# Norms with statistics taken ahead, two norms and the router's logits in one pass, and a rewritten binary FFN stage

## The chip, the cores and the metric

One core of a Trainium2 chip runs the whole program. The metric is device time in microseconds (us), median over runs; lower is better.

## The reference, cut to what matters

1250 nodes of 1024 features pass two layers, each of a graph attention, a mixer and an FFN, with residuals. The parts that the change touches are these (`x` is 1250 x 1024 throughout):

```python
s1 = x + elu(gat0(norm(x)))                 # agg0 ends here, kept in XR
a  = layernorm(ctx @ Wo + bo + xn, g1, be1) # o0, na
h  = gelu(a @ W1 + b1)                      # u0
m  = layernorm(h @ W2 + b2 + a, g2, be2)    # d0, nb
x2 = s1 + m                                 # nb
xt = layernorm(x2)                          # n1
logits = xt @ Wr + br                       # route, top 2 of 16 experts
...
bw1 = mean(abs(w1), 1) * sign(w1)           # last FFN: weights are binary
bw2 = mean(abs(w2), 1) * sign(w2)           # with one factor for each output
out = x3 + gelu(layernorm(x3) @ bw1.T + b1) @ bw2.T + b2
```

## The kernel before, in words

The program is a sequence of stages, each a block at whose end all engines meet. The nodes are ten tiles of 125 rows on the partitions; `tokC` (in the buffer bigC) holds the current rows, `featA` their transpose (features on partitions), `XR` and `XN` are copies in HBM. Order inside a stage is what each engine's program says; semaphores (`wait_ge`, `then_inc`) tie the engines. Weights stream through a ring of two slots (`load_slots`).

The stages in order: start, norm n0, h0, edges0, agg0 (L748), mix m0, output projection o0 (`phase_out`, L1233), norm na, up u0 (`phase_up`, L1316), down d0 (`phase_down`, L1353), norm nb, norm n1, `phase_route` (L1440), experts, norm n2, the second graph attention and mixer, output projection o1, and the last stage: norm n3, `phase_binarize`, up u1, down d1 into `out`.

- `phase_norm` (L375). First all statistics: per tile two bn_stats of 512 columns on VectorE (L467), then bn_aggr and a copy. Then a square root on ScalarE, a reciprocal, and per tile a pass of 1024 columns for subtract-and-scale (L513), one for the gain (L517), one for the offset (L518), in nb one more to add XR (L521), in n1 one more to keep the sum (L527). TensorE transposes the tile (L567) and ScalarE copies it from PSUM to featA (L554).
- `phase_out`: products of rounded high parts and rests (`three_products`, L577) in chunks of 256 output columns, ten tiles each, four PSUM banks in rotation. VectorE adds each to tokC (L1307) and, after the last tile of a chunk, adds the bias to the whole chunk (L1313).
- `phase_down`: the same in two chunks of 512 columns; evacuation L1433, bias of a chunk L1436.
- `phase_route`: loads Wr, TensorE forms the logits of all tiles (L1487), 8 matmuls of 16 columns a tile in float32, then VectorE selects experts from L1528 on. It also issues the loads of the first three experts.
- `phase_binarize` (L2590 is its TensorE block): 12 pieces of weights of 128 rows, two buffers. VectorE takes the sum of absolute values (L2579) and scales it (L2580), ScalarE the sign (L2570), VectorE forms w + (alpha*sign - w) in two passes (L2582, L2584), TensorE transposes it (L2597), VectorE copies it out (L2552).
- u1 multiplies in float32 (L1338), 12 outputs of 500 or 250 columns; ScalarE applies gelu (L1350). d1 splits h and the weights (ScalarE L1403, L1408; VectorE L1415, L1422) and forms three products; the output is stored in two halves of 2.5 MB.

## Time and profile before

| | us |
|---|---|
| median of 3 runs (3708.32 to 3713.29) | 3712.2 |
| the profiled execution's own time | 3712.91 |
| its span, first to last instruction | 3711.2 |
| TensorE busy / VectorE busy / ScalarE busy | 2926.9 / 1849.2 / 790.0 |

The profile lists busy time by engine over the span, groups of instructions by line and tile, what ended the idle time ahead of them, and windows with the clock that TensorE was granted (1.00 is 2.4 GHz, 0.50 is 1.2 GHz). TensorE is busy 79% of the span, but busy shares are averages over stages with different limits, and a matmul's end is modelled, so each stage is read by its own start and end.

### The profile page before, as it was taken

The numbers are of one execution on the slowest core, as the hardware profiler recorded it, in microseconds if no ns is written. First come the engines' busy times: TensorE is split into PE (matmuls) and PEld (weight loads), VectorE is DVE, ScalarE is ACT, GpSimd is POOL, SyncE is SP. The second block draws the span as 40 slices with busy tenths as digits, with TensorE's granted clock in tenths as the row PEclk, the third lists the DMA queues.
The fourth block names the chain that finished last, engine by engine and source line by source line (L and its number), as shares of the span: only waits on it lengthen the run. The fifth ranks groups of instructions, "written<-read, shape, count | busy, mean of one in ns | idle before, by whom it ended". The sixth has DMA issues, their size and how long they took to land. (4 is left out here: it accounts for less than half of the span.)

```text
span 3711.2 us, 52243 instructions
## 1 busy us (share of the span) xinstructions
PE 2926.9 (79%) x15844; PEld 2393.8 (65%) x15845; DVE 1849.2 (50%) x3192; ACT 790.0 (21%) x1430; POOL 489.0 (13%) x470
## 2 busy tenths in 40 slices
PE   2999899699998777069994638978888888679577
PEld 2865478588987645056662537867768777659545
DVE  4079941255445434832223447766566666352433
ACT  1110111222321021011221123333333333130111
POOL 0000000000000000000112034544344343000000
PEclk9999999899998879558997669999999999889778
DMA  4000012111114101134754243333233233541001
GB/s 145 27 23 0 1 40 57 37 37 38 35 48 139 45 12 56 57 128 160 280 199 129 77 91 99 95 83 91 76 81 88 72 87 82 146 95 35 23 23 61
DMA packets 208996, 287.30 MB, mean 77 GB/s; under 512 B 45158, under 2 KB 168787, under 8 KB 207769
## 3 DMA queue, kind: packets, MB, share of 16 engines
q1 hardware_dynamic: 149430, 194.42, 17.9%
q0 software_dynamic: 54320, 71.87, 7.2%
q10 hardware_dynamic: 5040, 18.35, 1.2%
q8 instruction: 119, 1.95, 0.2%
q14 instruction: 87, 0.71, 0.1%
HBM read 218.33 MB, written 64.60 MB: 76 GB/s over the span
## 5 line engine op out<-in xcount | busy, mean ns | idle before, releaser
L2151 POOL DMA_INDIRECT bigB<-XL,edge_ix x320 | 406.1, 1269 | 146.2 <-issue 73.1
L567 PE MATMUL banks<-ident,stage 125*128 125x125 f32 x400 | 85.0, 386 | 318.9 <-DVEq L529 310.2
L2191 PE MATMUL banks<-bigB,bigC 125*128 x960 | 264.5, 422 | 49.6 <-ACT bigC L2285 47.9
L577 PE MATMUL banks<-stage_r,featA_r 128*125 128x256 f32 x960 | 271.8, 283 | 21.4 <-DVE bigB_r L1297 13.1
L567 PEld LDWEIGHTS banks<-ident,stage 125*128 125x128 f32 x400 | 68.8, 203 | 335.3 <-issue 300.6
L1690 POOL DMA_INDIRECT featA<-XN,tok_i x35 | 33.0, 944 | 1904.5 <-POOLq L1473 1659.6
L577 PE MATMUL banks<-stage_r,bigB_r 128*125 128x256 f32 x960 | 272.1, 283 | 0.0
L2191 PEld LDWEIGHTS banks<-bigB,bigC 125*128 125x128 f32 x960 | 192.2, 205 | 101.1 <-issue 66.7
L577 PE MATMUL banks<-ring_r,featA_r 128*125 128x256 f32 (+1 forms) x800 | 246.0, 307 | 0.0
L740 PE MATMUL banks<-stage 125*125 125x500 f16 (+1 forms) x1068 | 221.8, 361 | 4.7 <-DVE stage L697 4.7
L577 PEld LDWEIGHTS banks<-stage_r,featA_r 128*125 128x125 f32 x960 | 180.6, 188 | 22.7 <-issue 22.7
L697 DVE TENSOR_SCALAR stage<-iota,more 125x1250 f16<-125x1250 f16 x356 | 194.4, 546 | 0.0
L740 PEld LDWEIGHTS banks<-stage 125*125 125x125 f16 x1068 | 123.4, 139 | 102.8 <-DVE stage L697 69.0
L577 PEld LDWEIGHTS banks<-stage_r,bigB_r 128*125 128x125 f32 x960 | 180.5, 188 | 0.3 <-issue 0.3
L577 PE MATMUL banks<-ring_r,bigB_r 128*125 128x256 f32 x640 | 179.9, 281 | 0.0
L781 PE MATMUL banks<-bigB,bigC 125*125 125x256 f32 (+1 forms) x800 | 175.4, 382 | 5.0 <-PEq L665 5.0
L781 PEld LDWEIGHTS banks<-bigB,bigC 125*125 125x125 f32 x800 | 151.0, 189 | 29.3 <-issue 5.3
L577 PEld LDWEIGHTS banks<-ring_r,featA_r 128*125 128x125 f32 x800 | 151.8, 190 | 7.6
L2324 ACT ACTIVATE bigC<-bigC x119 | 35.1, 295 | 518.3 <-DVE bigC L2472 518.1
L591 PE MATMUL banks<-ring,featA 128*125 128x256 f32 x640 | 140.3, 383 | 2.0 <-ACTq L615 2.0
L2216 PE MATMUL banks<-bigB_r,featA_r 128*125 128x256 f32 x480 | 135.4, 282 | 0.0
L2178 PE MATMUL banks<-stage_r,bigC_r 125*125 x712 | 113.7, 305 | 27.3 <-DVE bigC_r L2376 20.4
(399 smaller groups left out, 6403.2 us busy)
## 6 DMA issues: line engine op xcount, KB each, us to landing
bigC<-in_L_ffn_W SPq DMA_DIRECT2D x32, 1024.0 KB, 10.5
YS<-featA ACTq DMA_DIRECT2D x35, 512.0 KB, 4.3
bigC<-DR SPq DMA_DIRECT2D x80, 125.0 KB, 3.1
XN<-stage SPq DMA_DIRECT2D x20, 448.0 KB
ring<-in_L_mix_W_qkv SPq DMA_DIRECT2D x8, 1024.0 KB, 7.9
bigB<-XL,edge_ix POOLq DMA_INDIRECT x320, 4.0
KS<-bigC SPq DMA_DIRECT2D x20, 250.0 KB
VS<-bigC SPq DMA_DIRECT2D x20, 250.0 KB
```

Source lines behind the costliest of these rows:

```text
L567: m = nc.tensor.transpose(bank[2 * i + k // 4][:, (k % 4) * P:(k % 4 + 1) * P], y[:, i, k * 128:(k + 1) * 128], ident[0:P, 0:P])
L577: m = nc.tensor.matmul(out_, a, b, start=(i == 0), stop=(i == len(todo) - 1))
L591: m = nc.tensor.matmul(bank[u % 4][0:P, 0:cw], lhs(k, t), w[:, k, :], start=(k == 0), stop=(k == nk - 1))
L697: nc.vector.tensor_scalar(ohs[:, q, :], iota16[:], src_f[:, ds(j, 1)], None, ALU.is_equal).then_inc(s_oh, 1)
L740: m = nc.tensor.matmul(count, ohd[:, q, :], ohs[:, q, a:a + w], start=False, stop=False, skip_group_check=True)
L781: m = nc.tensor.matmul(bank[u % 4][0:P, 0:width], emat[:, d, t * P:(t + 1) * P], tokH[:, d, first:first + width], start=(d == 0), stop=(d ...
L1690: nc.gpsimd.indirect_dma_start(out=xg[t % 4], out_offset=None, in_=XN, in_offset=bass.IndirectOffsetOnAxis(ap=tok_i[:, t:t + 1].bitcast(U3 ...
L2151: nc.gpsimd.indirect_dma_start(out=xg[:, (k * 4 + g) * XW:(k * 4 + g + 1) * XW], out_offset=None, in_=XL, in_offset=bass.IndirectOffsetOnA ...
L2178: m = nc.tensor.matmul(bank[g // 2][0:P, (g % 2) * HID:(g % 2 + 1) * HID], oht[:, g * P:(g + 1) * P], sq(x[:, ds(t, 1), :]), start=False, ...
L2191: m = nc.tensor.matmul(sq(banks[:, ds((i + 2) % 3 + 5, 1), 0:XW]), pts[:, g, :], xg[:, ds(at * 4 * XW + g * XW, XW)], start=(g == 0), stop ...
L2216: m = nc.tensor.matmul(to, *((a, b) if what == "q" else (b, a)), start=(i == 0), stop=(i == len(todo) - 1), skip_group_check=True)
L2324: nc.scalar.activation(cs[:, ds(i % 4, 1)], negm[:, ds(w, 1)], ACT.Exp, scale=-1.0, bias=mnew).then_inc(s_cs, 1)
```

## The change

1. agg0 adds the offset `L0_mix_be2` to the residual that it keeps in XR: the offset row is loaded at the start, and one VectorE pass of 125x2560 a chunk is added at its head.
2. `phase_out` and `phase_down` add the bias to a chunk's residual ahead of the evacuations, not after them. They take bn_stats of the finished halves of a tile between the evacuations.
3. `phase_na` and `phase_mid` replace norms na, nb and n1. `phase_mid` does nb, the sum, n1, the store of XN and the logits in one pass over tiles.
4. `phase_route` starts from logits that are in PSUM bank 7.
5. `phase_last` replaces n3, binarize, u1 and d1. The matrices that TensorE multiplies by are bare signs; the factors are applied as the scale of gelu and, through a small HBM array `AL` (8x128, written four bytes at a time and read back as a row), on the way out. The activations are split in two, the signs need no second part: two products in place of four passes of float32 or three products. Each output tile is stored as soon as it is ready.

```diff
+                x3 = xch[c % 2]
+                st.link(nc.vector.tensor_tensor(x3, x3, brow[:, c * CW:(c + 1) * CW].rearrange("p (o n) -> p o n", o=1)
+                                                .to_broadcast([P, NT, CW]), ALU.add))
...
+                chunk = tokC[:, :, c * CW:(c + 1) * CW]
+                nc.vector.tensor_tensor(chunk, chunk, brow[:, c * CW:(c + 1) * CW]
+                                        .rearrange("p (o n) -> p o n", o=1).to_broadcast([P, NT, CW]), ALU.add
+                                        ).then_inc(s_ch, 1)
+                dve.wait_ge(s_ch, c + 1)
...
+                    if stats and c % 2 and t:
+                        dve.wait_ge(s_free, 4 + c * NT + t)
+                        stats_of(c, t - 1)
+                if stats and c % 2:
+                    dve.wait_ge(s_free, 4 + (c + 1) * NT)
+                    stats_of(c, NT - 1)
...
+def phase_na():
...
+                st.link(nc.vector.scalar_tensor_tensor(out=z[:, t % 2], in0=tokC[:, t, :], scalar=moments[:, t, 0:1],
+                                                       in1=rows[:, 0], op0=ALU.subtract, op1=ALU.mult))
+                nc.vector.scalar_tensor_tensor(out=tokC[:, t, :], in0=z[:, t % 2], scalar=sd[:, t:t + 1],
+                                               in1=rows[:, 1], op0=ALU.mult, op1=ALU.add).then_inc(s_y, 1)
...
+def phase_mid():
...
+            for t in range(NT + 3):
+                if t >= 3:
+                    sp.wait_ge(s_y, t - 2)
+                    in_parts(sp, XN[(t - 3) * P:(t - 2) * P, :], y[:, (t - 3) % 2], s_st[(t - 3) % 2])
+                if t < NT:
+                    if t >= 2:
+                        sp.wait_ge(s_x, t - 1)
+                    in_parts(sp, ain[:, t % 2], XR[t * P:(t + 1) * P, :], s_ad[t % 2])
+            load_slots(sp, took[0] + 2)
...
+                if t:
+                    logits(t - 1)
+            logits(NT - 1)
...
+                nc.scalar.activation(y[:, t % 2], tokC[:, t, :], ACT.Identity, bias=shift[:, t:t + 1],
+                                     scale=sd2[:, t:t + 1]).then_inc(s_y, 1)
...
+            def kept(t):
+
+                dve.wait_ge(s_sd2, t + 1)
+                st.link(nc.vector.reciprocal(sd2[:, t:t + 1], sd2[:, t:t + 1]))
+                nc.vector.tensor_scalar(more_than_1[:, t:t + 1], sd2[:, t:t + 1], 1.0, None, ALU.add)
+                nc.vector.scalar_tensor_tensor(out=shift[:, t:t + 1], in0=moments2[:, t, 0:1], scalar=-1.0,
+                                               in1=sd2[:, t:t + 1], op0=ALU.mult, op1=ALU.mult).then_inc(s_p, 1)
+                dve.wait_ge(s_p, t + 1)
+                nc.vector.tensor_scalar(tokB[:, t, :], tokC[:, t, :], more_than_1[:, t:t + 1], shift[:, t:t + 1],
+                                        ALU.mult, ALU.add)
...
-            pe.wait_ge(s_ld, 16)
-            for t in range(NT):
-                for k in range(KD):
-                    m = nc.tensor.matmul(bank[0][0:P, t * NEXP:(t + 1) * NEXP], featA[:, k, t * P:(t + 1) * P],
-                                         wr[:, k, :], start=(k == 0), stop=(k == KD - 1))
-            m.then_inc(s_lg, 1)
...
+def phase_last():
...
+    beside = [[t] for t in range(8)] + [[8, 9], [10, 11]]
...
+            sp.wait_ge(s_al, 2)
+            sp.dma_start(AL.rearrange("j p -> p j"), a2, allow_slow_non_contiguous=True).then_inc(s_ld, 16)
+            sp.wait_ge(s_ld, 16)
+            in_parts(sp, arow, row_bc(AL.rearrange("j p -> (j p)"), D), s_ld)
+            for t in range(NT):
+                sp.wait_ge(s_ok, t + 1)
+                in_parts(sp, out[t * P:(t + 1) * P, :], tokC[:, t, :], s_st)
+            sp.wait_ge(s_st, 32 * NT)
...
+                    to = bank[(0 if ch else 4) + m][:, 0:wd]
+                    for k in range(KD):
+                        for i, x in enumerate((x_hi, featA_r)):
+                            last = nc.tensor.matmul(to, s1[m][:, k, :], x[:, k, a:a + wd],
+                                                    start=(k + i == 0), stop=(k == KD - 1 and i == 1))
...
+                        pe.wait_ge(s_ev, u - 3)
+                    for m in range(4):
+                        for i, x in enumerate((x_hi, featA_r)):
+                            last = nc.tensor.matmul(bank[4 + u % 4][0:P, :], x[:, m, at], s2[:, m, half(h)],
+                                                    start=(m + i == 0), stop=(m == 3 and i == 1))
...
+                for q in beside[t]:
+                    weights_turned(q)
+            pe.wait_ge(s_we, turned_by(len(pieces)))
+            pe.wait_ge(s_lo, 8)
+            up(0)
+            pe.wait_ge(s_lo, 2 * NT)
+            up(1)
+            pe.wait_ge(s_ge, 4)
+            for t in range(3):
+                down(t)
+            pe.wait_ge(s_ge, 8)
...
+                nc.scalar.sign(w, w).then_inc(s_sg, 1)
...
+                    nc.scalar.activation(featA[:, m, a:a + wd], from_, ACT.Gelu, bias=bcol[:, 44 + m:45 + m],
+                                         scale=a1[:, m:m + 1]).then_inc(s_ge, 1)
+                    act.wait_ge(s_ge, 4 * ch + m + 1)
+                    nc.scalar.copy(x_hi[:, m, a:a + wd], featA[:, m, a:a + wd]).then_inc(s_hh, 1)
...
+            dve.wait_ge(s_row, 32)
+            for t in range(NT):
+                last = nc.vector.tensor_tensor(tokC[:, t, :], tokC[:, t, :], brow, ALU.add)
+            st.link(last)
...
+                    tmp = stage1[0:P, (u % 2) * 512:(u % 2) * 512 + 512]
+                    nc.vector.tensor_tensor(tmp, bank[4 + u % 4][0:P, :], arow[:, half(h)], ALU.mult
+                                            ).then_inc(s_ev, 1)
+                    dve.wait_ge(s_ev, u + 1)
+                    last = nc.vector.tensor_tensor(to, to, tmp, ALU.add)
+                last.then_inc(s_ok, 1)
```

In `phase_last`, VectorE does per tile one subtract-and-scale, one or two sums of absolute values, and two subtractions that leave the low part; ScalarE the signs in place, the rounded high part of the tile out of PSUM, and the turned signs out of PSUM. From gelu on, VectorE forms the low part of h, and for each half tile a product with the row of factors and an addition to tokC.

How the order moves, at the places of which the prediction speaks. VectorE between d0 and routing, before: the second of two tiles of norm nb's loop, and of n1's (`stage` is the temporary, `bigC` tokC, `bigB` the kept sum).

```order
L513 TENSOR_SCALAR stage<-bigC,small 125x1024
...
L517 TENSOR_TENSOR stage<-stage 125x1024
...
L518 TENSOR_TENSOR stage<-stage 125x1024
...
L521 TENSOR_TENSOR bigC<-stage 125x1024
...
L513 TENSOR_SCALAR stage<-bigC,small 125x1024
...
L527 TENSOR_TENSOR bigB<-bigC,stage 125x1024
```

And the change, one tile of `phase_mid` on the same engine:

```order
L1636 SCALAR_TENSOR_TENSOR stage<-bigC,small,stage 125x1024
L1639 SCALAR_TENSOR_TENSOR bigC<-stage,small 125x1024
L1643 BN_STATS small<-bigC 125x6 x2
L1645 BN_AGGR small<-small 125x2
L1646 TENSOR_SCALAR small<-small 125x1
L1652 RECIPROCAL small<-small 125x1
L1653 TENSOR_SCALAR small<-small 125x1
L1654 SCALAR_TENSOR_TENSOR small<-small 125x1
L1657 TENSOR_SCALAR bigB<-bigC,small 125x1024
```

Six passes of 1024 columns a tile became three, and the statistics of the second norm stand between them; the subtract-and-scale of n1 is on ScalarE.

TensorE in the last stage, before: the turned weights (L2597) in a block of their own, then u1.

```order
L404 UNCONDITIONAL_BRANCH
L2590 UNCONDITIONAL_BRANCH
L2597 MATMUL banks<-ident,stage 128x128 x64
L2556 UNCONDITIONAL_BRANCH
L1326 UNCONDITIONAL_BRANCH
L1338 MATMUL banks<-featA,bigB 128x500 x16
L1338 MATMUL banks<-featA,bigB 128x250 x8
```

And the change: tiles (L2841) and signs (L2806) in turn, then the first products.

```order
L2841 MATMUL banks<-ident,stage 128x125 x8
L2806 MATMUL banks<-ident,stage 128x128 x8
...
L2841 MATMUL banks<-ident,stage 128x125 x8
L2806 MATMUL banks<-ident,bigC 128x128 x8
L2817 MATMUL banks<-bigB_r,stage_r 128x418
L2817 MATMUL banks<-featA_r,stage_r 128x418
```

The transposes of weights stand among those of the tiles, one or two pieces a tile, and 64 matmuls of 418 columns are the first of three such groups.

## Rows read from the trace of the kernel before

**Rows 1.** The page: span, and DMA queue 1 (packets, MB, share of 16 engines).
```profile
span 3711.2 us, 52243 instructions
...
q1 hardware_dynamic: 149430, 194.42, 17.9%
```

**Rows 2.** Windows: us, busy us (instructions) of each engine, granted clock, DMA.
```profile
1475.60:1547.20 71.60, 0.00 (x0) 0.00 (x0) 60.16 (x77) 1.49 (x2) 0.00 (x0) 0.50 0.27 86
1547.20:1600.00 52.80, 19.24 (x80) 15.40 (x80) 35.68 (x58) 11.78 (x21) 0.00 (x0) 0.50 0.31 97
1600.00:1637.00 37.00, 33.78 (x160) 33.67 (x160) 0.56 (x7) 1.28 (x1) 0.00 (x0) 0.50 0.50 175
3468.50:3508.50 40.00, 12.11 (x80) 10.28 (x80) 26.64 (x49) 12.24 (x22) 0.00 (x0) 0.70 0.00 0
3508.50:3561.00 52.50, 16.79 (x64) 11.98 (x64) 44.05 (x64) 9.30 (x13) 0.00 (x0) 0.52 0.24 80
3561.00:3631.40 70.40, 69.46 (x192) 36.97 (x192) 0.00 (x0) 8.59 (x13) 0.00 (x0) 0.97 0.00 0
```

**Rows 3.** Timeline of VectorE, end of o0: start, us, instruction [idle before].
```profile
1270.04 2.83 DVE L1313 TENSOR_TENSOR bigC<-bigC 125x2560 f32<-125x2560 f32 x1
1273.38 2.47 DVE L467 BATCH_NORM_STATS2 small<-bigC 125x6 f32 x4 [0.51 <-PEq L1246]
```

**Rows 4.** Timeline of VectorE, end of o1 and of the program.
```profile
3468.93 2.83 DVE L1313 TENSOR_TENSOR bigC<-bigC 125x2560 f32<-125x2560 f32 x1
...
3694.90 5.49 DVE L1436 TENSOR_TENSOR bigC<-bigC,stage 125x5120 f32<-125x5120 f32 x1
```

**Rows 5.** Timeline of VectorE, end of d0, second norm, routing.
```profile
1470.02 5.49 DVE L1436 TENSOR_TENSOR bigC<-bigC,stage 125x5120 f32<-125x5120 f32 x1
1476.03 2.47 DVE L467 BATCH_NORM_STATS2 small<-bigC 125x6 f32 x4 [0.52 <-PEq L1369]
...
1600.13 0.29 DVE L1522 TENSOR_SCALAR stage<-iota,ids 125x125 f32<-125x125 f16 x1 [4.12 <-PEq L404]
...
1637.10 0.33 DVE L1528 TENSOR_TENSOR stage<-banks,stage 125x160 f32<-125x160 f32 x1 [36.32 <-PE banks L1487]
```

**Rows 6.** Timeline of ScalarE, end of norm na.
```profile
1335.27 0.58 ACT L554 COPY featA<-banks 128x500 f32 x1 [0.25 <-PE banks L567]
1336.12 1.28 ACT L1350 ACT_TABLE_LOAD   x1 [0.27 <-PEq L404]
```

**Rows 7.** Groups of the last stage: count, busy us, mean ns, idle before.
```profile
L1338 PE MATMUL banks<-featA,bigB 128*128 128x500 f32 x128 | 56.5, 600 | 1.0 <-PEq L2556 1.0
...
L513 DVE TENSOR_SCALAR stage<-bigC,small 125x1024 f32 x10 | 8.1, 813 | 6.7 <-DVE stage L513 4.2 <-PE banks L567 1.9 <-DVE small L494 0.5
...
L1422 DVE TENSOR_TENSOR bigB_r<-bigB,featA_r 128x500 fp32r<-128x500 f32 x10 | 6.0, 673 | 0.0
...
L2582 DVE SCALAR_TENSOR_TENSOR stage<-stage,small 128x1024 f32<-128x1024 f32 x4 | 5.1, 1285 | 0.4 <-DVE small L2580 0.3
...
L2579 DVE TENSOR_REDUCE small<-stage 128x1 f32<-128x1024 f32 x4 | 4.9, 1217 | 6.0 <-DMA stage<-in_L_ffn_w 5.9
...
L2570 ACT ACTIVATE stage<-stage 128x1024 f32<-128x1024 f32 x4 | 4.2, 1057 | 14.3 <-DMA stage<-in_L_ffn_w 14.3
...
L2580 DVE TENSOR_SCALAR small<-small 128x1 f32<-128x1 f32 x12 | 1.8, 154 | 0.4
```

**Rows 8.** Windows in norm na, columns as in rows 2.
```profile
1278.00:1279.00 1.00, 0.00 (x0) 0.00 (x0) 1.00 (x3) 0.00 (x0) 0.00 (x0) 0.50 0.00 0
```

**Rows 9.** Timeline of VectorE, start of o0's evacuations.
```profile
1165.93 1.09 DVE L1307 TENSOR_TENSOR bigC<-banks,bigC 125x256 f32<-125x256 f32 x3 [2.89 <-issue]
1167.46 0.42 DVE L1307 TENSOR_TENSOR bigC<-banks,bigC 125x256 f32<-125x256 f32 x1 [0.44 <-PE banks L577]
```

**Rows 10.** Chain of waits that ended last: start, us, what.
```profile
3636.36 57.78 PE banks L577 x240
```

**Rows 11.** DMA issues of the last stage: count, KB each, median us to landing.
```profile
stage<-in_L_ffn_w SPq DMA_DIRECT2D x4, 512.0 KB, 3.5
```

More of the change, by code:

```diff
@@ new lines, in _ @@
+                    for t in range(NT):
+                        for q in beside[t]:
+                            signs(q)
+                        for h in range(2):
+                            act.wait_ge(s_tr, 2 * t + h + 1)
+                            nc.scalar.copy(x_hi[:, 4 * h:4 * h + 4, t * P:(t + 1) * P],
+                                           bank[2 * (t % 2) + h][:, 0:4 * P].rearrange("p (k n) -> p k n", k=4)
+                                           ).then_inc(s_hi, 1)
+                        if t:
+                            for q in beside[t - 1]:
+                                weights_out(q)
@@ new lines, in _ @@
+                    low_of(NT - 1)
+                    dve.wait_ge(s_ab, len(pieces))
+                    nc.vector.tensor_scalar(a1, a1, 1.0 / D, None, ALU.mult).then_inc(s_al, 1)
+                    nc.vector.tensor_scalar(a2, a2, 1.0 / 512, None, ALU.mult).then_inc(s_al, 1)
+                    dve.wait_ge(s_row, 32)
+                    for t in range(NT):
+                        last = nc.vector.tensor_tensor(tokC[:, t, :], tokC[:, t, :], brow, ALU.add)
+                    st.link(last)
@@ L2604, in build @@
+                    lo_of_h(0)
+                    lo_of_h(1)
+                    for t in range(3):
+                        out_of(t)
+                    lo_of_h(2)
+                    for t in range(3, NT):
+                        out_of(t)
         feat_major = lambda x, k: x.rearrange("p (k n) -> p k n", k=k)
```

367 lines of the change are left out of this document (287 added, 80 removed).

## The prediction

> **What bounds the kernel now.** I read the page first: a span of 3711.2 us [rows 1], with the profiled execution at 3712.91 us, 0.7 above the median of 3712.2. No single engine bounds the whole, so I cut the span into windows at the blocks that the change touches [rows 2]. The reader is to see three kinds of stage. From 1475.6 to 1600 (norms nb and n1) VectorE works 60.2 of 71.6 us and 35.7 of 52.8 while TensorE does nothing but 19.2 us of transposes: a VectorE chain. From 1600 to 1637 TensorE works 33.8 of 37.0 us on thin logits while VectorE waits. In the last stage weights and norm take 92.5 us in which TensorE works 28.9, and u1 then takes 70.4 with TensorE full. Then the timelines give the edges between stages, the groups the price of one instruction, and the chain of waits what the last products cost.
>
> The norms' rows also show that they start late: in o0 and o1 a bias pass of 2.83 us stands behind the last evacuation [rows 3, 4], in d0 and d1 one of 5.49 us [rows 4, 5], and the block's end costs 0.5 more (idle before bn_stats, 0.51 and 0.52).
>
> **The change, part by part.** "T" is the end of the last evacuation ahead of a part.
>
> *na.* Before: T = 1270.04 [rows 3] to u0's first ScalarE instruction at 1336.12 [rows 6], 66.1 us. Now: two bn_stats behind T (a quarter of 2.47 us each [rows 3]), 1.3; block end 0.5; ten bn_aggr, a sum, the root and its reciprocal, 13 small operations at 0.154 plus hand-over [rows 7], 2.7: ready at T + 4.5. But the gain rows, which before had 20 us to arrive, are now awaited. Their traffic had ended by 1278, when the DMA share is 0.00 [rows 8], so T + 8. The issue moves 1.2 us earlier at most, behind a weight slot's load, and the bytes stay; I take T + 8 (bounds 4.5, rows never late, and 8). Ten tiles with two scalar_tensor_tensor of 1.285 and 0.04 of gap each [rows 7]: 26.5. Transposes (19.24/10 a tile [rows 2]) and copies (0.58 [rows 6]) behind the last tile: 3.3. Sum 37.8, **28.3 saved**. The copy back of a tile by ScalarE vanishes off the path.
>
> *o0's start.* The bias pass now precedes the first evacuation, which waited for a DMA till 1165.93 [rows 9]. TensorE had the fourth bank full just ahead of 1167.46, and gets the first one back at 1165.93 + 2.83 + 0.42 = 1169.2, not before 1167.4 as it did: **1.9 lost** (bounds 0 and 2.8). Later chunks see the pass where it was. In o1 a unit has 30 matmuls, not 24, and banks fill later: nothing. In d0 5.49 us stand against four banks of 12 x 0.241 = 2.9 us each [rows 10], two of them full when VectorE comes: 0.8 lost. The bn_stats between evacuations, 0.62 and an evacuation of 0.4 to 0.7 against a unit of 2.8 us or more, are hidden by TensorE; without that cover 54 of them would cost 33 us. agg0's four passes of 2.83 us stand where VectorE waits for TensorE's next tiles. Only the first falls behind finished work (0 to 2.8 us of delay for ScalarE's next chunk), with four banks of slack: nothing.
>
> *End of d0, nb, n1, logits.* Before: T = 1470.02 to the first use of the logits at 1637.10 [rows 5], 167.1 us. Now behind T: 1.3 + 0.5 to the block. In it 2.7 as above, then waits for the gain row and the first tile of XR, 0.5 MB each at a landing of 3.5 for the first [rows 11] and two more for the next: 5.7 in sum where the chain would have 2.7. A tile on VectorE: two passes 1.285 [rows 7], bn_stats 1.24, subtract-and-scale 0.81 [rows 7], five small operations (0.15 to 0.22) 0.9, gaps 0.35: 5.85, ten tiles 58.5. TensorE has 1.92 + 3.38 = 5.3 a tile (19.24 and 33.78 over ten [rows 2]) and stays below; ScalarE 1.2 + 1.2 + 0.2. Behind the last scale: ScalarE 1.2, then on TensorE the transposes and two tiles of logits, 1.9 + 3.4 + 3.4; block end 0.5. Routing's own start then waits for a 7.8 KB row, 3 us. I add 2 for store-before-load on SyncE's queue (below). Sum 1.8 + 5.7 + 58.5 + 0.4 + 10.4 + 3.0 + 2.0 = 81.8; saved 85.3, less the 0.8: **84.5**. The three experts' loads, which routing issues, lose the logits' time as cover. All of them fit in that window before (175 GB/s x 37 us = 6.5 MB [rows 2]); the rest of routing and the product with the experts' biases stay as cover, and only the first third is wanted then, 12 us: nothing. Without cover it would be 12 us less the 3 that stay.
>
> *Last stage.* Before: T = 3468.93 [rows 4] to 3711.2, 242.3 us. Now:
> - 1.3 + 0.5 as above; first tile written 6.3 later (first piece of weights after 3.5 [rows 11], its sum 1.2, a reciprocal, 0.81).
> - Tiles and weights together. TensorE: 80 transposes in 19.24 and 64 in 16.79 [rows 2], 36.0, both at 0.50 clock. VectorE: passes 8.1, sums 4.9 and eight of half width about 5.5, 20 low parts of 0.6 [rows 7], 30.5. ScalarE: 20 x 0.58, signs 4.2 [rows 7] and eight of half width about 5.0, 16 copies of 0.65: 31. TensorE sets the pace. The start of 6.3, the 36, and 1.3 of copies behind the last piece: 43.6. The windows show the clock at 0.70 where tiles come densely (3468.5 to 3508.5), so I take 42.
> - Up: 192 matmuls of 418 or 416 columns in the form of d1's products. Those took 57.78 us for 240 of 512 columns [rows 10], 0.241 each with a slow start in it; by columns 0.197: 37.8. In float32 it was 70.4 [rows 2].
> - Down: 160 of 512 columns at 0.241: 38.5, and 0.5 for waits. Per half tile TensorE needs 1.9, VectorE two passes of 0.69, so evacuations are covered. The splitting of h and weights ahead of d1 is gone or beside up.
> - Last evacuation 1.5, store of 0.5 MB at 3.5 plus issue and end, 4.5. Before it was 5.49 + 10.8.
>
> Sum 126.6: **115.7 saved**.
>
> Total: 28.3 - 1.9 + 84.5 + 115.7 = 226.6. 3712.2 - 226.6 = 3485.6; I say **3485**. A difference of 0.2%, 7.4 us, is about what a measurement of this kernel can tell from none.
>
> **Rule against row: the clock.** Rows first: TensorE worked 33.8 of 37.0 us on the logits and was granted 0.50 throughout, 1.2 GHz, while the shorter transposes of n3 stood in a window at 0.70 [rows 2]. The Trainium skill, "TensorE: Matmul & The Clock Gate", part 1, says that sustained matmul activity releases the gate from 1.2 to 2.4 GHz. By it the part with tiles and weights would take about 39 us, not 42, and the logits in the one-pass norm would cost half. The logits' row speaks against the second; the first is rival 2.
>
> **Rivals.**
> 1. *XR round trip* (slower than forecast). SyncE issues the store of tile t-3 ahead of the load of tile t. Lead: from the scales of t-3 to the second pass of t VectorE has 7.9 us; less 1.25 on ScalarE, 6.6. The round needs two issues (0.8) and 1 MB, 3.5 to 5.5 landing. Just enough; where it isn't, each of seven tiles waits 1 to 2 us, +7 to +15: 3497. The overlap of stores and loads speaks for it.
> 2. *Full clock early in the last stage*. If the clock were 1.00 there as in u1's window (0.97 [rows 2]), TensorE's 36 us would be about 18, and ScalarE would set the pace: 6.3 + 31 + 1.3 = 38.6, 3.4 less; with up starting at full clock too, 1.5 more off: 3480. It is what the skill's rule says.
> 3. *The factor row comes late.* AL is written four bytes at a time, 1024 pieces; no row shows such a write. Lower bound: spread over 16 engines, packets of the queue's mean. 17.9% of 16 x 3711 us over 149430 packets [rows 1] is 0.071 us; 64 in a row 4.5 us. Upper: all on one engine, 73 us. The row is wanted by VectorE ahead of h's low part, and TensorE needs that 25 us into up; AL starts 4 us ahead of up, so 29 us less 3.5 for reading back are covered, 25. I take the lower, nearest in kind, hence nothing; at the upper, 73 - 25 = +48: 3533. **The side of slower** is the same mechanism at another price: past 25 + 227 us for 1024 pieces, 0.246 us each one after another, the kernel is slower than before, e.g. at 0.3 us each 307 - 25 = +282, 3767. Against it: a whole 0.5 MB transfer lands in 3.5 us.
> The skill's page "DMA: Bandwidth & Descriptors", specifications, says that under 512 bytes an engine reads, modifies and writes; twice the lower bound, 9 us, still hidden.
> 4. *The change doesn't pay in the last stage*: the new products run at float32's rate (0.44 us for 500 columns, 56.5/128 [rows 7]). Then up stays at 70 and down takes 160 x 0.45 = 72: +66, 3551. The 57.78 us for d1's same form speak against it.
>
> **How the numbers follow.** Forecast as summed 0.60 (own range 3473 to 3500: na's rows 3 either way, tile pace 0.3 x 10, last stage 5 either way); XR round trip 0.19; gate 0.12; row late, moderate 0.05; float32 rate 0.03; slower 0.01. The range 3465 to 3515 holds the first three. Faster 0.985, within 0.2% 0.005, slower 0.01.
>
> **What would show it.** Right: nothing but two bn_stats and ten bn_aggr between the last evacuation and the first tile's pass; VectorE's period of a tile near 5.9 us between d0 and routing, with waits for DMA XR under 1 us; first use of the logits 3 us into routing; up's groups of 64 in 12.6 us, down's half tiles 1.9 us apart. Wrong: VectorE waiting on XR or the gain row, TensorE waiting on VectorE's low part of h, a gap of more than 5 us behind the last product, or a tile period in the last stage over 4.2 us.

## The result, and the profile after

The changed kernel takes **3470.3 us** (median of 4 runs, 3466.0 to 3475.8) against 3712.3 before (4 runs, 3708.3 to 3713.3): a ratio of 0.935, 95% interval 0.934 to 0.937. The profiled execution has a span of 3467.3 us, 243.9 less than the 3711.2 of [rows 1]. Runs of one kernel spread over some 10 us, so a difference of a few us between two kernels is read from the stages of their profiles, not from the medians. The forecast was 3485, with 226.6 saved.

The page of the kernel after: span, busy time, and the span in 40 slices.

```profile
span 3467.3 us, 51139 instructions
...
PE 2856.4 (82%) x15764; PEld 2363.5 (68%) x15765; DVE 1801.9 (52%) x3172; ACT 795.6 (23%) x1455; POOL 489.6 (14%) x470
...
PEclk9999999899999888858998578999999999988999
```

VectorE lost only 47 us of work and TensorE 70, yet 244 us went: most of the gain is work that now stands beside other work. The timeline of VectorE shows it stage by stage. T is again the end of the last evacuation, so 1270.91, 1445.14 and 3352.00 us for o0, d0 and o1.

```profile
1164.73 2.83 DVE L1318 TENSOR_TENSOR bigC<-bigC 125x2560 f32<-125x2560 f32 x1 [2.59 <-DMA bigC<-XN]
1167.59 1.42 DVE L1327 TENSOR_TENSOR bigC<-banks,bigC 125x256 f32<-125x256 f32 x4
...
1270.84 1.27 DVE L1312 BATCH_NORM_STATS2 small<-bigC 125x6 f32<-125x512 f32 x2
1272.41 0.86 DVE L1517 BATCH_NORM_AGGREGATE small<-small 125x2 f32<-125x12 f32 x10 [0.30 <-PEq L1255]
...
1281.02 1.28 DVE L1525 SCALAR_TENSOR_TENSOR stage<-bigC,small,stage 125x1024 f32<-125x1024 f32 x1 [7.05 <-DMA stage<-in_L_mix_be]
1282.34 1.28 DVE L1527 SCALAR_TENSOR_TENSOR bigC<-stage,small 125x1024 f32<-125x1024 f32 x1
1283.54 1.28 DVE L1525 SCALAR_TENSOR_TENSOR stage<-bigC,small,stage 125x1024 f32<-125x1024 f32 x1
...
1450.75 1.28 DVE L1636 SCALAR_TENSOR_TENSOR stage<-bigC,small,stage 125x1024 f32<-125x1024 f32 x1 [2.40 <-DMA stage<-in_L_mix_g]
1454.29 1.28 DVE L1639 SCALAR_TENSOR_TENSOR bigC<-stage,small 125x1024 f32<-125x1024 f32 x1 [2.25 <-DMA stage<-XR]
...
1485.93 1.28 DVE L1639 SCALAR_TENSOR_TENSOR bigC<-stage,small 125x1024 f32<-125x1024 f32 x1 [0.21 <-DMA stage<-XR]
...
1520.64 0.29 DVE L1740 TENSOR_SCALAR stage<-iota,ids 125x125 f32<-125x125 f16 x1 [13.00 <-PEq L1550]
...
1523.36 0.32 DVE L1745 TENSOR_TENSOR stage<-banks,stage 125x160 f32<-125x160 f32 x1 [2.20 <-DMA stage<-in_L_ffn_br]
...
3357.00 1.22 DVE L2909 TENSOR_REDUCE small<-stage 128x1 f32<-128x1024 f32 x1 [2.44 <-DMA stage<-in_L_ffn_w]
```

Read against [rows 3] and [rows 5]: the bias pass behind the last evacuation is gone, two bn_stats and ten bn_aggr are all that is left of the statistics, and na's first pass then waits 7.05 us for its rows. The pair of norms waits 2.40 for its gain and 2.25 for the first tile of XR, and after that once, 0.21 us. The logits are used at 1523.36, 78.2 us behind d0's last evacuation, where it was 167.1.

Windows of the kernel after, columns as in [rows 2]: na; the pair of norms at its steady pace and its tail; the last stage.

```profile
1281.00:1309.00 28.00, 19.28 (x80) 15.41 (x80) 24.90 (x20) 11.55 (x20) 0.00 (x0) 0.50 0.00 0
1465.00:1485.00 20.00, 15.56 (x74) 15.00 (x72) 19.19 (x40) 8.64 (x15) 0.00 (x0) 0.50 0.62 191
1485.00:1505.00 20.00, 18.81 (x90) 18.49 (x90) 19.09 (x35) 8.04 (x14) 0.00 (x0) 0.50 0.60 181
1505.00:1521.00 16.00, 15.01 (x72) 14.79 (x72) 2.83 (x12) 6.02 (x10) 0.00 (x0) 0.50 0.20 64
3353.80:3360.80 7.00, 1.55 (x8) 1.55 (x9) 4.49 (x14) 2.63 (x4) 0.00 (x0) 0.67 0.90 342
3360.80:3366.80 6.00, 5.08 (x37) 4.85 (x36) 6.00 (x9) 5.04 (x10) 0.00 (x0) 0.82 0.38 121
3366.80:3372.80 6.00, 4.57 (x41) 4.11 (x39) 6.00 (x11) 6.00 (x13) 0.00 (x0) 1.00 0.32 94
```

In the pair of norms VectorE is at its limit and TensorE right behind it, at half clock. In the last stage the clock is at full speed from 3363 us on, while tiles and weights are turned (the means were 0.70 and 0.52 in [rows 2]), and there VectorE works 6.00 of 6.00 us. It is back at 0.50 from 3386.9 to 3390.3, over the first nine products of `up`, behind a wait of TensorE of 2.2 us.

The chain of waits of the kernel after, its last pieces:

```profile
3386.80 26.15 PE banks L2817 x128
3412.95 11.14 PE banks L2831 x48
3424.09 12.15 PE banks L2817 x64
3436.24 26.07 PE banks L2831 x112
...
3462.34 0.70 DVE stage L2965
```

From the first `up` product to the last `down` product TensorE never waits.

The saving by part, from the two timelines:

| part | forecast us | measured us |
|---|---|---|
| ahead of o0 (VectorE's last step there 1149.64, now 1148.74) | 0 | +0.9 |
| o0 | -1.9 | -1.8 |
| na (66.1 to 38.2) | +28.3 | +27.9 |
| u0 and d0 | -0.8 | -2.1 |
| d0's end to the use of the logits (167.1 to 78.2) | +85.3 | +88.9 |
| from there to o1's last evacuation (1831.8 to 1828.6) | 0 | +3.2 |
| last stage (242.3 to 115.3) | +115.7 | +127.0 |
| sum | +226.6 | +244.0 |

Of the 127.0 us of the last stage, 57.5 lie ahead of its first `up` product (92.3 before, 34.8 now), 32 in `up`, 25.5 in `down` and 12 behind the last product.

### The profile page after: what moved, and what is told of

It is laid out like the page before. It is cut to its first block and busy times, and to the rows that moved or that the text cites. A ratio compares the mean times of both kernels' runs of the same rounds, so it can differ in the third digit from the quotient of the medians.

```text
span 3467.3 us, 51139 instructions
## 1 busy us (share of the span) xinstructions
PE 2856.4 (82%) x15764; PEld 2363.5 (68%) x15765; DVE 1801.9 (52%) x3172; ACT 795.6 (23%) x1455; POOL 489.6 (14%) x470
## 5 line engine op out<-in xcount | busy, mean ns | idle before, releaser
L578 PE MATMUL banks<-ring_r,featA_r 128*125 128x256 f32 (+1 forms) x720 | 214.0, 297 | 0.0
L2541 ACT ACTIVATE bigC<-bigC x119 | 35.1, 295 | 510.0 <-DVE bigC L2689 509.5
L568 PE MATMUL banks<-ident,stage 125*128 125x125 f32 x160 | 34.2, 388 | 135.3 <-DVEq L530 130.8
L578 PEld LDWEIGHTS banks<-ring_r,featA_r 128*125 128x125 f32 x720 | 136.6, 190 | 3.8
L592 PEld LDWEIGHTS banks<-ring,featA 128*125 128x125 f32 x640 | 121.2, 190 | 21.4 <-ACTq L616 3.1
```

Of the source, the lines that this page charges most:

```text
L578: m = nc.tensor.matmul(out_, a, b, start=(i == 0), stop=(i == len(todo) - 1))
L592: m = nc.tensor.matmul(bank[u % 4][0:P, 0:cw], lhs(k, t), w[:, k, :], start=(k == 0), stop=(k == nk - 1))
L2541: nc.scalar.activation(cs[:, ds(i % 4, 1)], negm[:, ds(w, 1)], ACT.Exp, scale=-1.0, bias=mnew).then_inc(s_cs, 1)
```

## The experiments

Twelve kernels ran, each beside the kernel before on the same chip; every profile shows one execution. Times are medians; where a stage is named, its length is read from that run's profile. The program around the stages is the changed kernel's in all of them.

### The last stage alone

```diff
-            phase_na()
+            phase_norm("na", gain=(A["L0_mix_g1"], A["L0_mix_be1"]), keep=True, eps=1e-12)
...
-            phase_mid()
+            phase_norm("nb", gain=(A["L0_mix_g2"], A["L0_mix_be2"]), add=XR, keep=True, turn=False, eps=1e-12)
+            phase_norm("n1", keep_sum=True, store=XN)
```

> The changed kernel with the old norms na, nb and n1 and the old logits put back: of the change it keeps the last stage, the statistics taken ahead in o1 and the bias passes ahead of the evacuations. Theory (the parts add): 3470.3 + (27.9 - 2.8) for na + (88.9 - 5.5) for nb, n1 and the logits = 3579, since the bias passes of 2.8 and 5.5 us no longer stand behind the last evacuations; from the last evacuation of o1 to the end 115 us as in the changed kernel, and the first `up` product 35 us behind that evacuation. Rival (the last stage is quick only because of what ran before it, the full clock in it for one): that stretch is 120 us or more and the time 3584 or more. It also tells where 3.2 us between the start of routing and the end of o1 went: if they are there without the new norms, the stretch from the first use of the logits to the last evacuation of o1 is 1828.6 as after; if the norms made them, 1831.8 as before.

Since agg0 already adds the offset `L0_mix_be2` to XR and the old nb adds it once more, this kernel computes with that offset twice; its amount of work is the old one. Measured 3577.9 us (3576.9 to 3581.4), ratio 0.964 [0.962, 0.966]. From o1's last evacuation to the end 115.6 us, the first `up` product at 35.1: **the last stage's gain is its own**, and the parts add. The stretch in the middle was 1827.4, less than in either kernel, so the 3.2 us by which it is shorter in the changed kernel do not need the new norms.

### The logits apart

Routing has its old pass over the tiles with L1487's matmuls again, and the pair of norms loses them:

```diff
-                        if t:
-                            logits(t - 1)
-                    logits(NT - 1)
```

> The changed kernel with the logits as a pass of their own in routing again. Theory: the 33.8 us of thin matmuls stand bare again, with a wait of about 3 us for the router's weights, less 6.75 us of the last two tiles' logits and about 4 us of waits that they replace: +26 to +28, 3497. Within the norm VectorE sets the period of a tile, so it stays at 5.4 us. Rival (TensorE at 5.3 of 5.4 us sets it): the period falls to 5.2 or less, and the whole gain is 2 us smaller. If the prediction's claim that the three experts' loads stay hidden is right, nothing else moves.

Measured 3500.2 us (3493.7 to 3502.3), ratio 0.942 [0.941, 0.944]. From d0's end to the use of the logits it is 103.8 us against 78.2, **+25.6**, and the period of a tile stays (passes with XR at 1458.12 and 1501.85, eight periods of 5.47; 1458.55 and 1502.25 in the changed kernel, 5.46). VectorE sets it. The window of the bare logits shows what came back on the path:

```profile
1513.00:1549.00 36.00, 33.74 (x160) 33.67 (x160) 0.47 (x7) 1.20 (x1) 0.00 (x0) 0.50 0.51 179
```

Between the two spans lie 32.8 us; 7.0 of them are a longer stretch in the middle, for which no reason was found (below).

### The weights behind the tiles

```diff
-                        for q in beside[t]:
-                            weights_turned(q)
+                    for q in range(12):
+                        weights_turned(q)
```

(ScalarE's signs and copies and VectorE's sums likewise.)

> The last stage with the twelve pieces of weights turned behind the ten tiles, no longer between them. Theory (VectorE's and ScalarE's work beside each other set the pace, TensorE at full clock does not): tiles alone 10 x 2.1 us of VectorE, then pieces at ScalarE's 1.2 us a 512-wide block, 19 us, so the first `up` product comes at 46 us behind the last evacuation of o1 where it was 34.8: +11, 3481. The granted clock tells what the transposes do to it: theory, the tiles' transposes alone (1.9 of each 2.1 us) raise it to full speed within the stretch; rival, it stays at 0.50 as long as only tiles are turned, and rises behind, and then each tile's transposes keep 1.9 us.

Measured 3481.3 us (3480.5 to 3483.1), ratio 0.938 [0.936, 0.939]. The first `up` product comes 45.6 us behind o1's last evacuation where it was 34.8: **+10.8**, what interleaving is worth. Windows of this kernel, tiles first, then weights:

```profile
3359.30:3366.30 7.00, 4.67 (x24) 4.06 (x24) 5.73 (x10) 3.06 (x6) 0.00 (x0) 0.61 0.59 217
3366.30:3373.30 7.00, 4.08 (x32) 3.37 (x32) 7.00 (x12) 3.66 (x8) 0.00 (x0) 1.00 0.00 0
...
3379.30:3385.30 6.00, 4.37 (x19) 3.28 (x17) 4.74 (x5) 4.83 (x8) 0.00 (x0) 0.51 0.12 37
3385.30:3391.30 6.00, 3.60 (x26) 2.60 (x25) 2.35 (x4) 6.00 (x12) 0.00 (x0) 1.00 0.55 148
```

The tiles' transposes alone raise the clock to 1.00 too, as the theory had it; it falls back where tiles end and weights begin, and rises again among the weights. VectorE is full beside the tiles and ScalarE beside the weights: each stage has a slack engine that the other could have used.

### The statistics inside again

```diff
                     for t in range(NT):
+                        for c in range(2):
+                            last = nc.vector.bn_stats(half_stats[:, t, c * 6:c * 6 + 6], tokC[:, t, c * 512:c * 512 + 512])
+                    st.link(last)
+                    for t in range(NT):
                         last = nc.vector.bn_aggr(moments[:, t, :], half_stats[:, t, :])
```

(in all three norms, and taken out between the evacuations)

> The statistics (twenty bn_stats of 0.62 us a norm) stand at the start of na, of the pair of norms and of the last stage again, no longer between the evacuations ahead; all else as changed. Theory (each wait for a row or the first weights covers part of them): na 11.1 - 7.0 = +4.1, the pair 11.1 - 2.4 for its gain row and up to 2.2 for the first tile of XR = +6.5 to +8.7, the last stage 11.1 - 2.4 = +8.7; sum +19 to +22, 3490. Rival (the statistics between evacuations were not free): o0, d0 and o1 end earlier than in the changed kernel, by more than 1 us each, and the sum is that much smaller.

Measured 3489.2 us (3484.5 to 3490.8), ratio 0.939 [0.938, 0.941]. na 42.0 for 38.2 (+3.8), the pair 84.3 for 78.2 (+6.1), the last stage 122.4 for 115.3 (+7.1, its first `up` product +8.7). From first to last evacuation o0 takes 103.3 us with and without them, d0 46.5, o1 129.5. **Statistics between evacuations are free; ahead of a norm they are worth 17 us here, not the 33 that 54 instructions of 0.62 take**, since the waits for rows and weights that stay cover part of them. The theory had 19 to 22; the pair and the last stage came out below its figures, and 4 us of the 18.9 between the medians are a longer stretch in the middle (1832.7).

### The factors stored four times

```diff
-                    sp.dma_start(AL.rearrange("j p -> p j"), a2, allow_slow_non_contiguous=True).then_inc(s_ld, 16)
-                    sp.wait_ge(s_ld, 16)
+                    for i in range(4):
+                        sp.dma_start(AL.rearrange("j p -> p j"), a2, allow_slow_non_contiguous=True).then_inc(s_ld, 16)
+                        sp.wait_ge(s_ld, 16 * i + 16)
```

> The store of the 1024 factors AL, four bytes each, is made four times, one after the other, before they are read back. In the changed kernel's trace the store takes 9.5 us from its issue to the read-back's issue; the row lands some 3.5 us behind that, near 3398.8, and VectorE's low parts of h need it only by 3410.4 (down begins at 3413, less four low parts of 0.65), so 11.6 us are slack. Theory: 3 x 9.5 = 28.5 more, less 11.6 = 17 us of waiting in the last stage, 3487. Rival (the 9.5 us is mostly latency that the next store does not pay): less, down to 3 x 3.5 = 10.5, which the slack hides, 3470.

Measured 3486.2 us (3484.8 to 3488.8), ratio 0.939 [0.938, 0.941]. TensorE's timeline has the wait in `down`:

```profile
3426.43 0.76 PE L2832 MATMUL banks<-ring_r,bigB_r 128*125 128x512 f32 x1 [17.52 <-DVE featA_r L2956]
```

The stores and the read-back on SyncE's queue, in this kernel (first two lines) and in the changed one:

```profile
3381.74 28.67 SPq L2790 DMA_DIRECT2D AL<-small  x4
3419.44 0.77 SPq L245 DMA_DIRECT2D more<-AL  x2
...
3385.79 0.38 SPq L2789 DMA_DIRECT2D AL<-small  x1
3395.31 0.77 SPq L245 DMA_DIRECT2D more<-AL  x2
```

Four stores take 37.7 us from the first issue to the read-back's, one takes 9.5: **9.4 us a store of 1024 four-byte pieces**, with nothing saved when they follow each other, so the rival falls. The three more are 28.2 us, of which 17.5 were waited for: the slack in the changed kernel is 10.7 us, not the 11.6 that I had read ahead of the run. Rival 3 of the prediction is settled: the row comes in time. The last stage grew by 19.7 us, not 17.5: behind the wait TensorE stood at 0.50 for 4.5 us, with `down` products of 0.43 us for 0.23.

### Wide products beside the thin ones

```diff
+                            nc.tensor.matmul(bank[6][:, 0:256], ident16[:, :], ones[:, :].bitcast(BF16), start=True,
+                                             stop=True)
```

(behind each of the 80 matmuls of 16 columns)

> In the pair of norms each thin matmul of the logits (16 columns) is followed by one that nobody needs: 256 columns of bf16 into a bank that is free. The question is whether the thin matmuls stay at half clock because they are thin. Theory (they do, and wide ones raise the clock to full): 7.0 us of TensorE a tile at half clock become 3.5, VectorE keeps the period at 5.4, and the tail behind the last tile shrinks by 3 to 5 us: 3466. Rival (the clock stays at 0.50): TensorE needs 1.93 + 3.39 + 8 x 0.21 = 7.0 a tile and sets the period; ten tiles of 1.6 more and 3.4 in the tail: +18, 3488.

Measured 3463.0 us (3453.6 to 3463.4), ratio 0.932 [0.931, 0.934]; yet from d0's end to the use of the logits it is 78.2 us, just as without. **Both theories failed.** The timeline of TensorE in this kernel, where the clock changes, and two of its windows:

```profile
1479.09 0.44 PE L1573 MATMUL banks<-stage,featA 128*125 128x16 f32 x2
1479.37 0.38 PE L1575 MATMUL banks<-ones,ident 128*128 128x256 bf16 x1
1479.54 0.37 PE L1573 MATMUL banks<-stage,featA 128*125 128x16 f32 x2
...
1480.12 0.29 PE L1573 MATMUL banks<-stage,featA 128*125 128x16 f32 x2
1480.25 0.27 PE L1575 MATMUL banks<-ones,ident 128*128 128x256 bf16 x1
1480.36 0.29 PE L1573 MATMUL banks<-stage,featA 128*125 128x16 f32 x2
...
1482.36 1.08 PE L1585 MATMUL banks<-ident,stage 125*128 125x125 f32 x8 [1.11 <-ACT stage L1603]
...
1487.80 1.93 PE L1585 MATMUL banks<-ident,stage 125*128 125x125 f32 x8 [2.29 <-ACT stage L1603]
```

```profile
1480.00:1485.00 5.00, 3.89 (x45) 3.60 (x43) 4.79 (x10) 2.38 (x4) 0.00 (x0) 1.00 0.59 185
...
1490.00:1495.00 5.00, 5.00 (x30) 4.75 (x30) 4.82 (x10) 2.38 (x4) 0.00 (x0) 0.50 0.60 182
```

The clock did rise, at 1479.6: a thin and a wide product together take 0.45 us ahead of it and 0.24 behind. TensorE is then quicker than VectorE and ScalarE feed it, waits 1.11 and 2.29 us, and the clock is back at 0.50 from 1486.5, within the second wait. And a wide product beside a thin one costs almost nothing at half clock (0.45 for both, 3.38/8 = 0.42 for the thin one alone), so the rival's price of 0.21 each was wrong. The time of 3463, near the theory's 3466, is no sign for the theory: of the 6.0 us between the two spans 4.1 lie in the middle stretch and 1.8 ahead of d0's end.

### The clock held

As before, with `wide(100)` ahead of the first tile, `wide(3)` behind each thin product of tiles 0 to 7, `wide(24)` in the first tile, which has no logits beside it.

> In wide_beside the clock rose to 1.00 at 1479.6, after 13.5 us in which TensorE hardly paused, and fell again when TensorE, quicker now, waited 1.1 and 2.3 us for ScalarE. Here it gets more work that nobody needs: 100 wide bf16 products ahead of the first tile, and three behind each thin product of tiles 0 to 7, none in the last two. Theory (the clock follows how dense TensorE's work is, not whether its products are thin): 1.00 through most of the pair of norms; the last tiles' transposes take 1.1 and their logits 1.7 each where they take 1.9 and 3.4, and from d0's last evacuation to the first use of the logits it is 72 us, not 78: 3464. Rival (thin products hold the clock down whatever stands beside them): 0.50 in most of the stretch, TensorE needs 1.93 + 8 x 0.9 = 9 a tile and sets the period: 78 + 10 x 3.6 = 114 us, 3506.

Measured 3461.3 us (3455.6 to 3470.6), ratio 0.934 [0.932, 0.935]. Windows of the pair of norms:

```profile
1450.00:1460.00 10.00, 8.43 (x78) 7.30 (x75) 8.17 (x11) 0.20 (x1) 0.00 (x0) 1.00 0.46 139
1460.00:1470.00 10.00, 8.03 (x59) 6.53 (x60) 9.61 (x20) 3.83 (x6) 0.00 (x0) 0.83 0.54 158
1470.00:1480.00 10.00, 8.55 (x85) 7.49 (x83) 9.26 (x20) 4.77 (x8) 0.00 (x0) 1.00 0.57 172
1480.00:1490.00 10.00, 8.89 (x91) 7.88 (x89) 9.60 (x20) 4.42 (x8) 0.00 (x0) 1.00 0.60 185
```

**The clock is held through thin products**, so the rival falls. From d0's end to the logits it is 74.6 us, not 72: the tail is 4.3 us shorter (last XR pass to the logits' use 16.8, was 21.1), but VectorE waits 0.39 and 0.98 us for XR on the way. 3.1 to 3.6 us (77.8 in the changed kernel run beside it) are what the clock is worth here. The medians, 9 us apart, do not show it: these runs spread over 15 us, the profiled one is the fastest of them, and of the 14.9 us between its span and that of the changed kernel beside it 9.8 lie in the middle stretch (1819.4) and 2.3 ahead of d0's end.

### The copy to tokB on ScalarE

```diff
-                        nc.vector.tensor_scalar(tokB[:, t, :], tokC[:, t, :], more_than_1[:, t:t + 1], shift[:, t:t + 1],
-                                                ALU.mult, ALU.add)
...
+                            nc.scalar.activation(tokB[:, t - 1, :], tokC[:, t - 1, :], ACT.Identity,
+                                                 bias=shift[:, t - 1:t], scale=more_than_1[:, t - 1:t])
```

> In the pair of norms the copy to tokB (0.81 us a tile) is made by ScalarE, not VectorE. VectorE's period would be 4.6 us a tile, ScalarE's 3.8. Theory (TensorE at half clock stands right behind VectorE): its 1.93 + 3.39 = 5.3 a tile set the period and nearly nothing is won, 1 us: 3469. Rival (VectorE alone sets it): 4.6 a tile, 8 us less, 3462.

Measured 3466.8 us (3459.9 to 3470.6), ratio 0.935 [0.933, 0.936]; the pair takes 76.4 us for 77.8 in the changed kernel run beside it: -1.4, near the forecast of 1 (the medians' intervals overlap). But the reason of the theory is not what the trace shows. The timeline of VectorE in this kernel:

```profile
1467.33 1.28 DVE L1642 SCALAR_TENSOR_TENSOR bigC<-stage,small 125x1024 f32<-125x1024 f32 x1 [1.41 <-DMA stage<-XR]
...
1478.16 1.28 DVE L1642 SCALAR_TENSOR_TENSOR bigC<-stage,small 125x1024 f32<-125x1024 f32 x1 [1.57 <-DMA stage<-XR]
...
1488.90 1.28 DVE L1642 SCALAR_TENSOR_TENSOR bigC<-stage,small 125x1024 f32<-125x1024 f32 x1 [1.59 <-DMA stage<-XR]
...
1499.43 1.28 DVE L1642 SCALAR_TENSOR_TENSOR bigC<-stage,small 125x1024 f32<-125x1024 f32 x1 [1.29 <-DMA stage<-XR]
```

VectorE steps at 4.6 us and then waits 1.3 to 1.6 for XR at every second tile, 5.33 us a tile in the mean, and never for TensorE: the prediction's rival 1, the round trip with the store of tile t-3 ahead of the load of tile t, comes true as soon as VectorE is 0.8 us quicker. TensorE, at 5.3 us a tile, would have set nearly the same period, so the theory's figure is right by luck. Three things stand within 0.2 us of each other: VectorE 5.46, TensorE 5.3, the round trip 5.3.

### Rows fetched a stage earlier

```diff
-            rows = stage3[0:P, 0:2 * D].rearrange("p (i n) -> p i n", i=2)
+            rows = more[0:P, 0:2 * D].rearrange("p (i n) -> p i n", i=2)
...
-                    dve.wait_ge(s_row, 64)
```

(the loads stand in o0's SyncE program; likewise gain, router's weights and bias, and two tiles of XR in d0's)

> Rows and tiles that the norms and routing wait for are fetched a stage earlier into free places: na's gain and offset during o0, the pair's gain, the router's weights and bias and the first two tiles of XR during d0. Theory: na loses its wait of 7.0 us, the pair its waits of 2.4 and 2.25, routing its wait of 2.2: 13.9 less, 3456. Rival (1 MB and 1.7 MB more in o0 and d0 delay what those stages wait for themselves, residual or weights): o0 or d0 gets longer by more than 1 us and the gain is that much less.

Measured 3455.5 us (3451.4 to 3458.5), ratio 0.931 [0.929, 0.932]. na 31.2 us for 38.2, the pair with the start of routing 71.3 for 78.2: **13.9 us, the sum of the four waits**, to 0.1 us. o0 took no longer (103.3), d0 0.3 longer, so the rival falls.

### More moves, and a faster version

`best1` is `rows_early` with o0's first bias pass behind its evacuations, d0's bias passes on VectorE during u0, and the last stage's first piece of weights fetched during o1:

```diff
+                    @block.vector
+                    def _(dve):
+                        dve.wait_ge(s_b, 32)
+                        nc.vector.tensor_tensor(tokC, tokC, stage3[0:P, 0:D].rearrange("p (o n) -> p o n", o=1)
+                                                .to_broadcast([P, NT, D]), ALU.add)
```

> rows_early, and three moves more: in o0 the bias pass of chunk 0 behind its evacuations again, d0's bias passes on VectorE while it has nothing to do in u0, and the first piece of the last stage's weights fetched during o1. Theory: on top of rows_early 1.8 in o0, 1.1 in d0 and the wait of 2.4 ahead of the first piece's sum: 5.3 less than rows_early, 3451. Rival: the row for d0's bias or the piece for the last stage delays a weight slot; or o0's 1.8 do not come back since VectorE waits for the residual there anyhow: 3454.

Measured 3448.0 us (3443.8 to 3450.3), ratio 0.929 [0.928, 0.930], 7.6 less than `rows_early` beside it. From the residual's arrival to the last evacuation o0 takes 104.2 us, not 106.2 (forecast 1.8 less). The last stage gives 3.5: 2.0 at its start, and 1.5 because `up` started at full clock (0.19 us a product from its first, not 0.35 for nine of them). u0 and d0 together give 0.4 (forecast 1.1): d0 gave 1.2, and u0 lost 0.8, since the clock stood at 0.50 for its first 4.5 us, not 2.9. The middle stretch happened to be 4.9 shorter; without it the moves are worth 5.9 us (forecast 5.3), and the two kernels' intervals just overlap.

`best2` is `best1` with 70 wide products ahead, two behind each thin one of tiles 0 to 7, and tokB on ScalarE:

> best1 (3448) with both: 70 wide products ahead, two behind each thin one of tiles 0 to 7, and the copy to tokB on ScalarE. Theory (with the clock held TensorE needs 1.1 + 8 x 0.36 = 4.0 a tile, so that VectorE's 4.6 sets the period): 6 us less for the tail and 8 for the period: 3434, and 57 us from d0's last evacuation to the first use of the logits where best1 has 71. Rival (the clock isn't held over the pauses that are left): 0.50 in part of the stretch, 3440 to 3450.

Measured 3441.6 us (3439.6 to 3445.9), ratio **0.928** [0.927, 0.929], the fastest kernel here; its interval overlaps `best1`'s. From d0's end to the logits 65.8 us, where the theory said 57 and `best1` has 71.2. Most of the miss is the XR round trip again: four waits of 1.6 to 1.7, 6.5 us in sum, keep VectorE at 5.26 us a tile. The rival came true beside it, in the clock and in the time: TensorE paused for 2.1 and 2.0 us between tiles, and the clock was at 0.50 in parts of the stretch, the longest of them here:

```profile
1457.20:1467.30 10.10, 9.54 (x54) 8.99 (x55) 8.09 (x19) 6.31 (x10) 0.00 (x0) 0.50 0.65 203
```

The last stage, the same program as `best1`'s, takes 113.9 us here and 111.7 there, with the first `up` products at half clock again: its 1.5 us by the clock are not won for good. A third buffer for XR would be the next step; it was not tried.

### The changed kernel once more

> The changed kernel as it is, once more beside the next three. Theory: the stretch from the first use of the logits to o1's last evacuation (1828.6 us in the changed kernel, 1831.8 before, 1824.5 to 1835.6 in the traces of these experiments) differs again by some us although nothing differs; its time lies within 3470 +- 5. Rival: it repeats to within 1 us, and then the differences between the experiments in that stretch have causes.

Measured 3470.4 us (3469.7 to 3474.8), ratio 0.936 [0.935, 0.937]. The middle stretch in the profiles, in us:

| kernel | first use of the logits to o1's last evacuation | of it the second graph attention |
|---|---|---|
| before | 1831.8 | 1020.7 |
| changed kernel, again, weights_behind, al_x4 (the same program up to there) | 1828.6, 1829.2, 1828.0, 1828.1 | 1017.9, 1017.2, 1017.4, 1017.8 |
| last_only, logits_apart | 1827.4, 1835.6 | 1020.3, 1020.2 |
| stats_inside | 1832.7 | 1017.7 |
| wide_beside, rows_early, best1, wide_held, best2 | 1824.5, 1830.4, 1825.5, 1819.4, 1824.2 | 1014.1, 1014.1, 1013.9, 1013.2, 1013.9 |
| scale_by_act | 1821.8 | 1011.1 |

**My theory fell, the rival nearly holds**: four profiles of the same program agree to 1.2 us, while programs that differ only ahead of the first use of the logits differ by 16 (`wide_held`, `logits_apart`; `best1` and `best2` differ in o1 too). In the graph attention (from VectorE's first instruction there to its last), whose code is the same in all, it goes in steps of some 3 us (1020, 1017, 1014, 1011); the experts' stage took 331 us in ten of the fourteen profiles and 328 in the other four. That the steps belong to the program and not to the run is shown for one program alone, the others having one profile each. What makes them is open; no experiment addressed it.

## Why the prediction was right, and where it was off

The time, 3470.3, lies in the range and 15 us below the forecast. Most of that gap is the last stage's start.

- **na: right.** 27.9 saved for 28.3. The rows were awaited, till T + 10.1, not T + 8, and the period of a tile was 2.52, not 2.65. `rows_early` shows the wait's price, 7.0 us.
- **o0's start: right** (1.8 lost for 1.9, and 1169.2 less 1167.4 is 1.8 too). d0's start was forecast at 0.8 and is 1.1. Another 1.05 is lost in u0, which no step named: u0 starts at half clock, for its first 3.7 us before (to 1339.9) and 5.8 now (to 1315.0), and half of the difference is lost.
- **The pair of norms: mechanism right, four terms off.** Forecast 81.8 (with a term of 0.4 that no sentence of it explains), measured 78.2. The first pass with XR came 9.2 us behind T, not 7.5, since the first tile of XR landed later than priced: 1.6 more. The tile's period averages 5.33 us (1454.29 to 1502.25 in nine), not 5.85: 5.46 in eight of them, where I had given the five small operations 0.9 and gaps 0.35 and they overlap, and 4.3 in the first, which has no pass for tokB. That is 4.7 less. The 2 us for store-before-load did not come, though only just (`scale_by_act`). The tail, 21.1 us from the last pass with XR on, was 1.4 longer, since the last tile's transposes queued behind the logits of tiles before it, TensorE at half clock being nearly as slow as VectorE. The experts' loads stayed hidden, as forecast.
- **The last stage: its start mis-sized, by the clock.** Forecast 43.8 from o1's last evacuation to the first `up` product, measured 34.8; the step that failed is "TensorE sets the pace" with 36 us of transposes at 0.50. Rival 2 was the true case for most of it: from 3363 on TensorE was at 1.00, eight transposes took 1.0 us, not 1.9, and VectorE set the pace at 2.48 us a tile and half piece. I had priced rival 2 with ScalarE as the next limit at 31 us and VectorE at 30.5; from 3360 to 3386 they worked 24.1 and 26.0 of 26 us, VectorE without a pause. The other half of rival 2, `up` at full clock from its start, did not come. `up` took 38.3 (37.8 forecast), `down` 37.2 (39.0), the tail 5.0 (6.0). By the rule of the Trainium skill, "TensorE: Matmul & The Clock Gate", part 1, that sustained matmul activity releases the gate, my estimate for the part with tiles and weights was about 39, where I took 42; the trace agrees with its direction and goes further, to 33.0. What misled me is the 0.70 of [rows 2], the mean of two levels. Cut where the level changes, the same stretch of the kernel before has the dense transposes of n3 at 1.00:

```profile
3473.40:3497.00 23.60, 3.76 (x18) 3.76 (x19) 16.59 (x39) 2.04 (x6) 0.00 (x0) 0.50 0.00 0
3497.20:3510.60 13.40, 8.15 (x63) 6.32 (x61) 5.59 (x7) 8.79 (x17) 0.00 (x0) 1.00 0.05 13
```

- **The rule against the row, second half.** Thin products kept the clock at 0.50 while TensorE worked 33.8 of 37.0 us in [rows 2] and 33.7 of 36.0 in `logits_apart`. That differs from the Trainium skill's rule of sustained activity ("TensorE: Matmul & The Clock Gate", part 1), and here the measurement decides. The same products with wide ones beside them ran at 1.00 (`wide_held`), and there those of the last two tiles, with none beside them, still did.
- **Rival 1** false in this kernel, and one small step away. **Rival 3**: lower bound 4.5 us, measured 9.4 to 9.5; slack 10.7 (I had 25 less the price), so nothing was lost. The Trainium skill's "DMA: Bandwidth & Descriptors", specifications, says that under 512 bytes an engine reads, modifies and writes; the doubling to 9 us was my estimate from it, and the trace agrees with the figure. Whether that is the reason no run shows. **Rival 4**: false, 0.19 us a product of 418 columns.
- **3.2 us of the saving are luck of the program**, by the table above, in a stretch that the change touches only in o1; 2.8 of them lie in the second graph attention. Of the 17.4 us by which the saving passed the forecast, 9.0 are the last stage's start, 3.6 the pair of norms and 3.2 this luck.

## What to carry to other kernels

Put a chain's reduction between the evacuations of the matmul ahead of it, then look which row or weight the shortened chain now waits for: four such waits were 13.9 us here, and fetching them one stage earlier gave all of it back. When a stage is made faster, list every other path whose period lies within 10% of the new one, since the next step on the same engine gains nothing: here VectorE, TensorE and a DMA round trip stood within 0.2 us, and taking 0.8 us a tile off VectorE gave 1.4 us in all. And price TensorE's work at both clocks, with the limit of the next engine for the fast one; a mean clock between 0.50 and 1.00 is a mix of the two levels, so cut the window until each part shows one of them.

## What was not expected of the hardware

- TensorE's clock stayed at 0.50 with 33.7 of 36.0 us full of float32 products of 16 columns (`logits_apart`), and rose to 1.00 when each had a bf16 product of 256 columns beside it (`wide_beside`). That second product added only 0.03 us at half clock.
- It fell back in `wide_beside` behind a pause of 1.1 us and within one of 2.3; in `wide_held` it stayed at 1.00 over one of 1.6. In the last stage, working 4.57 of 6 us on transposes alone, it stayed at 1.00.
- Identical code took 1011 to 1021 us in the second graph attention, in steps of about 3 us, the same in four profiles of one program (within 0.7 us) and different in programs that differ ahead of it.
- A store of 1024 pieces of four bytes takes 9.4 to 9.5 us, 9 ns a piece, and four in a row take four times that.
